# A gated delta-rule layer on eight cores: masks loaded in the first phase, and one boundary reordered

**Trace summary.** How to read it: one execution, slowest core, us unless ns; L and a number is a source line. 1 busy time by engine, 2 the same in 40 slices (tenths; PEclk the granted TensorE clock), 3 DMA queues, 4 the chain that set the end, 5 groups by cost and what they waited for, 6 DMA issues and landing times.

```text
span 759.2 us, 16311 instructions; the slowest of 8 cores (756.4 to 759.9 us)
## 1 busy us (share of the span) xinstructions
PE 643.9 (85%) x6032; PEld 470.2 (62%) x6032; DVE 530.7 (70%) x1331; ACT 323.8 (43%) x976; POOL 383.0 (50%) x458
## 2 busy tenths in 40 slices
PE   4849677564879999999999999998999998999973
PEld 1424333234567787787787787786767676768653
DVE  3897989896547557667567577677586859655394
ACT  1756556571535554444444344444334343321100
POOL 7051433434364575676666676775556565641000
PEclk9998889896799999999999999999999999998996
DMA  8189695726744633532624614422403040080000
GB/s 256 49 215 281 191 298 148 236 79 210 213 135 125 196 85 112 182 111 86 222 70 127 195 33 124 153 71 86 140 1 141 2 140 1 2 289 17 1 0 7
DMA packets 57314, 95.48 MB, mean 126 GB/s; under 512 B 3570, under 2 KB 38259, under 8 KB 54804
## 3 DMA queue, kind: packets, MB, share of 16 engines
q1 hardware_dynamic: 55220, 90.78, 38.0%
q10 hardware_dynamic: 2016, 3.67, 2.8%
HBM read 65.83 MB, written 27.82 MB: 123 GB/s over the span
## 4 chain that ended last, share of the span: by engine, by line
PE 58%; DVE 9%; ACT 3%; issue 2%; DVEq 0%; ACTq 0%
PE ps L672 20%; PE ps L667 5%; PE ps L657 5%; PE ps L696 4%; PE ps L709 4%; PE ps L678 3%; PE ps L715 2%; PE ps L730 2%; PE ps L683 2%; DVE p_top L1534 2%; DVE p_zw L1540 2%; PE ps L855 2%; ACT p_cols L891 1%; PE ps L1384 1%; PE ps L808 1%
## 5 line engine op out<-in xcount | busy, mean ns | idle before, releaser
L1159 POOL TENSOR_TENSOR p_wd<-p_wd,p_rows 128x128 f32<-128x128 f32 (+2 forms) x95 | 108.1, 1138 | 76.4 <-DVE p_wd L995 76.4
L891 ACT ACTIVATE p_rows<-ps 128x256 f32<-128x256 f32 x128 | 51.6, 403 | 184.6 <-PE ps L657 184.6
L672 PE MATMUL ps<-p_wd,p_gp 128*128 128x128 f32 x672 | 112.8, 289 | 2.8 <-POOL p_wd L1159 2.8
L995 DVE TENSOR_TENSOR p_gp<-ps,p_mn 128x256 f32<-128x256 f32 x224 | 102.0, 491 | 7.1 <-PE ps L667 7.1
L193 PE MATMUL ps<-p_xT,p_w 128*128 128x512 f32 (+1 forms) x256 | 100.3, 548 | 3.9 <-DMA p_w<-wpack 3.9
L672 PEld LDWEIGHTS ps<-p_wd,p_gp 128*128 128x128 f32 x672 | 90.0, 193 | 17.6 <-issue 10.2
L193 PEld LDWEIGHTS ps<-p_xT,p_w 128*128 128x128 f32 x256 | 49.6, 205 | 57.9 <-issue 47.3
L270 DVE SCALAR_TENSOR_TENSOR p_y<-ps,p_cw,p_y 128x511 f32<-128x511 f32 (+2 forms) x144 | 79.4, 605 | 7.7 <-ACT p_y L216 7.3
L1159 POOL TENSOR_TENSOR p_state<-p_state,p_decay 128x512 f32<-128x512 f32 x60 | 76.6, 1276 | 6.3 <-DMA p_decay<-scratch_ac 6.3
L995 DVE TENSOR_TENSOR p_u<-ps,p_ru 128x128 f32<-128x128 f32 x128 | 37.2, 291 | 58.2 <-PE ps L672 56.9
L1159 POOL TENSOR_TENSOR p_ru<-p_rows 128x128 f32<-128x128 f32 x128 | 60.8, 476 | 26.5 <-ACT p_kt L891 25.6
(11 more groups left out here) (188 smaller groups left out, 1327.1 us busy)
## 6 DMA issues: line engine op xcount, KB each, us to landing
p_decay<-scratch_ac SPq DMA_DIRECT2D x15, 1024.0 KB, 7.0
p_w<-wpack SPq DMA_DIRECT2D x16, 512.0 KB, 10.1
p_ia<-scratch_ia SPq DMA_DIRECT2D x14, 512.0 KB, 5.0
p_ke<-scratch_ke SPq DMA_DIRECT2D x14, 512.0 KB, 6.2
scratch_ia<-p_ia SPq DMA_DIRECT2D x3, 2048.0 KB, 9.1
scratch_ke<-p_ke SPq DMA_DIRECT2D x3, 2048.0 KB, 11.4
p_strength<-scratch_beta ACTq DMA_DIRECT2D x14, 256.0 KB, 4.6
p_kk<-scratch_kk SPq DMA_DIRECT2D x14, 256.0 KB, 6.3
```

The costliest lines, as they stand in the source:

```text
L672: return nc.tensor.matmul(out, lhsT, rhs, start=False, stop=True, skip_group_check=True)
L891: copy = lambda o, i: nc.scalar.activation(o, i, ACT.Copy)
L995: mul = lambda o, a, b: nc.vector.tensor_tensor(o, a, b, ALU.mult)
L1159: mul = lambda o, a, b: nc.gpsimd.tensor_tensor(o, a, b, ALU.mult)
```

**Old kernel.**

- median of 3 runs: 763.62 us (763.58 to 768.21)
- the profiled execution's own time: 762.2 us
- span of the page: 759.2 us
- spans of the eight cores: 756.4 to 759.9 us
- mean granted clock of the cores: 0.942 to 0.954
- PE busy: 643.9 us (85%)
- DVE busy: 530.7 us (70%)
- POOL busy: 383.0 us (50%)
- ACT busy: 323.8 us (43%)

**Reference program.**

```python
q = silu(conv(x @ Wq.T)); k = silu(conv(x @ Wk.T)) * SCALE; v = silu(conv(x @ Wv.T))
a = sigmoid(x @ Wa.T + ba); beta = sigmoid(x @ Wb.T + bb)
def step(St, inp):
    kt, qt, vt, at, bt = inp
    Sk = einsum('bhij,bhj->bhi', St, kt)
    err = Sk - vt
    Sn = at[..., None] * St - (bt[..., None] * err)[..., None] * kt[:, :, None, :]
    ot = einsum('bhij,bhj->bhi', Sn, qt)
    return (Sn, ot)
...
x = _layernorm(x + attention(x))
x = _layernorm(x + feed_forward(x))
```

**Change tried.** The three mask tiles `mh`, `mn` and `mq` move from the tiles of the second phase to the `keep` tiles, and their loads are issued in the first phase, behind the weights of the first two groups. On TensorE, `prepare(0)` (the transposes and products of the first leaf) is issued ahead of `boundary(-1)` (the transpose of its values). On GpSimd, the clearing of the state is issued behind the first leaf's `ru` product, with a semaphore of its own.

```diff
         load(0)
         load(1)
+        hooks["masks"](sp)
         sp.wait_ge(sig["beta"], 1)
...
-    mh, mn, mq = sb("mh", [P, GROUPS, HG]), sb("mn", [P, 2, P]), sb("mq", [P, GROUPS, X])
...
+    def masks_in(sp):
+        for dst, name in ((mh[:, :, :], "mh"), (mn[:, :, :], "mn"), (mq[:, :, :], "mq")):
+            sp.dma_start(dst, din[name]).then_inc(sig["consts"], 16)
+
+    hooks.update(other_groups=other_groups, first_chunks=first_chunks, masks=masks_in)
 
     def sync(sp):
         start(sp)
-        for dst, name in ((mh[:, :, :], "mh"), (mn[:, :, :], "mn"), (mq[:, :, :], "mq")):
-            sp.dma_start(dst, din[name]).then_inc(sig["consts"], 16)
...
-        boundary(-1)
         for m in range(FIRST):
             prepare(m)
+        boundary(-1)
         for c in range(CHUNKS):
...
     def gpsimd(pool):
         start(pool)
-        nc.gpsimd.memset(state[:, :, :], 0.0)
         mul = lambda o, a, b: nc.gpsimd.tensor_tensor(o, a, b, ALU.mult)
...
         for m in range(FIRST):
             writes_to(m)
+        nc.gpsimd.memset(state[:, :, :], 0.0).then_inc(sig["cleared"], 1)
+        pool.wait_ge(sig["cleared"], 1)
         for c in range(CHUNKS):
...
-                "qq": sb("qq", [P, H, OUT]), "ident": sb("ident", [P, P])}
+                "qq": sb("qq", [P, H, OUT]), "ident": sb("ident", [P, P]),
+                "mh": sb("mh", [P, GROUPS, HG]), "mn": sb("mn", [P, 2, P]), "mq": sb("mq", [P, GROUPS, LEAF * HG])}
```

More of the change, by code:

```diff
@@ L503, in recur @@
     pq, pb = sb("pq", [P, GROUPS, CHUNK, HG]), sb("pb", [P, GROUPS, CHUNK, HG])
-    al, dd, cio, qq, oa, ident = (keep[n] for n in ("al", "dd", "cio", "qq", "oa", "ident"))
+    al, dd, cio, qq, oa, ident, mh, mn, mq = (keep[n] for n in ("al", "dd", "cio", "qq", "oa", "ident", "mh", "mn", "mq"))
     PK, DP, CT, GB, B6, B7 = (0, 1), (2, 3), 4, 5, 6, 7
@@ L509, in recur @@
     HALVES = (range(0, 2), range(2, 4))
-    sig = signals(sem, "p2_", "decay_in consts pk1 pk2 first u ci ct_mm ct_ev gb_mm gm ru wn wold zd z0 scaled_near found_near scaled_far found_far gc_mm gc_ev ut_mm ut_a ut_v t2_mm ur_a ur_v bs_mm bs_a bs_v bt_mm up_mm st sa dpq pqadd pqd bsq_mm bsq_ev btq_mm pb_ev pb psum out xt_in ones abs sums_mm thr tern piece_out wg_in gate_mm gate gate_out", "chunk_in piece_in")
+    sig = signals(sem, "p2_", "decay_in consts cleared pk1 pk2 first u ci ct_mm ct_ev gb_mm gm ru wn wold zd z0 scaled_near found_near scaled_far found_far gc_mm gc_ev ut_mm ut_a ut_v t2_mm ur_a ur_v bs_mm bs_a bs_v bt_mm up_mm st sa dpq pqadd pqd bsq_mm bsq_ev btq_mm pb_ev pb psum out xt_in ones abs sums_mm thr tern piece_out wg_in gate_mm gate gate_out", "chunk_in piece_in")
     AHEAD, FIRST = LEAVES - 1, 1
@@ L575, in first_chunks @@
             sp.dma_start(dst, part).then_inc(sig["chunk_in"][c % 2], 16)
-    hooks.update(other_groups=other_groups, first_chunks=first_chunks)
+    def masks_in(sp):
+        for dst, name in ((mh[:, :, :], "mh"), (mn[:, :, :], "mn"), (mq[:, :, :], "mq")):
+            sp.dma_start(dst, din[name]).then_inc(sig["consts"], 16)
+    hooks.update(other_groups=other_groups, first_chunks=first_chunks, masks=masks_in)
     def sync(sp):
         start(sp)
-        for dst, name in ((mh[:, :, :], "mh"), (mn[:, :, :], "mn"), (mq[:, :, :], "mq")):
-            sp.dma_start(dst, din[name]).then_inc(sig["consts"], 16)
         def load_pieces(number, ks):
```

**Outcome.** Change in run time: -0.42%.

Over 22 runs of each kernel the median fell from 764.28 to 761.1 us. The ratio is 0.9958 with a 95% interval of 0.9943 to 0.9973, that is 3.2 us (2.1 to 4.4) of 764.28. It is a small gain, but clear of the noise.

What follows compares the result with a forecast made beforehand. The filler passes' end bounded the gain at 3.4 us; 2.6 to 3.4 us was counted, likeliest 3.2, plus 0.2 for the clock. 763.6 - 3.2 - 0.2 gives 760.2 us, likely between 758.4 and 762.4.

Steps and rivals of the forecast that it cites:

- The bound by the filler passes: Pass from projection to recurrence: TensorE's 48 filler passes end at 188.71, transposes began at 192.11; gain at most 3.4 us.
- What held the values before: Start of the recurrence: VectorE, free at 185.86 us, waits 4.80 us for the last mask; GpSimd's clearing fits idle time.
- The order on TensorE: First leaf: with its transposes ahead of the values' transpose, the masked product moves 3.4 us, from 193.61 to about 190.2.
- The clock: TensorE after its idle gap at the pass: staying at full clock could give 1 to 2 us more; 0.2 counted.
- the small part: The 0.2 us counted of the 1 to 2 us that TensorE's clock could give by staying high.
- The decays: GpSimd's first state product: decays come 3.4 us earlier, but stores ahead start only about 2.6 us earlier, possibly limiting the gain.
- The other side: First phase: masks ahead of beta's store delay VectorE's strengths some 2 us, decays keep most gain; time about 765 us.

**Why the prediction held, and where a term was mis-sized.**

The prediction said 760.2 us, 3.4 us below before, within 758.4 to 762.4. The kernel took 761.1 us, 3.2 us below 764.28. Times inside the pass from projection to recurrence are means of the eight cores of one execution, counted from the start of VectorE's last reciprocal of the first phase. "State product" is GpSimd's first product of the state with chunk 0's decays, which stands ahead of the `wd` product that TensorE needs next. The main cause is the early masks: with the masks kept and loaded in the first phase and nothing else changed, the kernel took 0.9952 (0.9931 to 0.9972) of the time before, as much as the whole change (0.9958). With the reorderings alone it took 0.9998 (0.9971 to 1.0025).

- **The bound by the filler passes: right for the transposes.** The prediction said that TensorE could not begin the first leaf's transposes before its filler passes (the 48 of L201) end, and that this bounds the gain at 3.4 us. The transposes moved from 9.60 to 6.04 us, that is by 3.56 us, and began where the passes ended (6.21 us by the rows, in which the two overlap a little).
- **What held the values before: a link was missed.** The prediction put the start of VectorE's turning of the values (two instructions) at 190.66 us down to the last mask and took the clearing of the state for work in GpSimd's idle time. In the trace before, the turning of the values took 1.06 to 2.59 us, and ended 0.61 to 0.62 us behind the clearing on all eight cores, though it had begun anywhere from 6.62 to 8.16 us; with the clearing moved away alone it took 0.76 us on all, the transposes began 0.75 us earlier, and the time hardly moved (0.9994, interval 0.9979 to 1.0009). With the masks early and the clearing where it was, the transposes began 3.44 us earlier. So the masks were the larger wait, and the clearing the last link of it. With early masks neither counts, since the values are turned (by 4.95 us) before the clearing starts (6.93 us even with the old order).
- **The order on TensorE: not needed.** The prediction let the masked product (VectorE's first of the first leaf) gain its 3.4 us because TensorE was to issue what it needs ahead of the values' transpose. With the early masks and the old order the masked product came 0.11 us later and the time was the same: the values are ready before TensorE is.
- **The clock: the mis-sized term.** The prediction allowed 1 to 2 us if the clock stayed up and counted 0.2. Up to the store of chunk 0's decays the clock did stay up, at 1.00 where it had been 0.50. It was worth 2.56 us by then: 0.59 between the transposes and the masked product (0.92 us against 1.51) and 1.97 from there to that store (11.81 us against 13.78). So the leaves gained 6.12 us by then, where 3.4 us and the small part were counted. In two kernels with late masks (one with both reorderings, one with TensorE's reordering and the clearing at the third leaf) the cores of one execution differed in this: the second piece took 11.8 us where the clock held, 14.0 to 14.3 where it fell, and 13.0 on two cores where it was down for a shorter part. Behind the state product the clock fell in the changed kernel too, on all eight cores for about 7 us (14 on one); before, it fell for about 3 us on the six that had idled 1.61 us or more there, and not on the two that had idled 0.55 and 0.72 us.
- **The decays: the right place, but not held before the change, and they took the clock's gain back.** The prediction named this path as the one that could hold the gain back: the decays were to come 3.4 us earlier, but the last group's stores ahead of them in the queue to start only 2.6 us earlier. Before the change the load of the decays followed the leaves (their store at 24.89 us, landed 2.25 us later, the load issued at 28.02), and the last of the big stores had landed at about 25.2 us. Those stores then began 1.92 us earlier in the mean (2.59 on the core that the prediction read) and the last landed at about 23.8, only 1.4 us earlier. After the change the decays' store came at 18.77 us, took 4.90 us to land with the last group's stores ahead of it, and the load (issued at 24.31) had to wait for those stores too. The first state product gained 3.57 us of the 6.12, and TensorE's idle time behind it grew from 1.85 to 4.38 us. With one of the four stores moved behind the load the state product came 2.23 us earlier still, at 27.55 us; with the same edit on the kernel before it came no earlier (34.27 against 33.35 us). The sum came out near the forecast although two of its parts, the clock's 2.56 us and the decays' hold of 2.55 us (6.12 less 3.57), were each far larger than it counted. That they cancel is luck: nothing ties the one to the other.
- **The other side: a small delay that nothing waited for.** The masks queued in the first phase were to delay the strengths (beta) by some 2 us. SyncE's queue was idle there: in the trace after, the masks are issued from 8.33 to 10.20 us and the store of beta at 19.00 us, as before. The strengths' load was issued at 21.88 us in the mean of the eight cores, against 20.93, so 0.96 us later. But VectorE's first use of them waited 0.3 us for ScalarE in both kernels and not for the strengths, and the last reciprocal of the phase began at 180.95 us, against 181.18.

From the state product to the end of the core's span the two kernels take nearly the same, 544.09 and 543.88 us in the mean (this stretch ran from 543.23 to 545.46 us over the eight kernels traced). So the 3.57 us gained at the state product are what the end shows, and they lie within the measured 3.2 us (2.1 to 4.4).

**What to carry to other kernels.**

A transfer that everything behind a phase change waits for, and that depends on nothing, belongs into the first idle stretch of its queue, at the cost of a tile that lives longer. After such a gain look for the next thing that arrives at a fixed time: here big stores that were harmless while the leaves were slow became the limit. Of 6.12 us gained at the decays' store 2.55 were lost again by the state product, and moving one store behind the decays' load gave 2.23 of them back. A wait made longer in this way can also cost TensorE its clock a second time. Where a wait names a DMA, look also at how long the instruction behind it takes: on one core it took 2.59 us for 0.76 us of work, and that pointed to a second engine in the way.

**What the runs showed of the hardware that was not expected.**

- **A write-only instruction of GpSimd held VectorE.** The 1.80 us clearing of a 128x2048 tile, which reads nothing, stretched two VectorE instructions from SBUF to SBUF from 0.76 us to as much as 2.59 us; a VectorE product with one operand in PSUM and one in SBUF took 1.28 us beside it, as without it. The Trainium skill, "SBUF — State Buffer", section "SBUF: two separate sides", says that a VectorE instruction in a two-port mode and a GpSimd instruction lock their shared port pair for the whole instruction, the other being blocked. The traces agree: on all eight cores before the change the turning ended 0.61 to 0.62 us behind the clearing.
- **A small store lands with the large ones ahead of it.** The two 64 KB stores of the decays landed in 4.90 us in the mean with the 1,792 KB store ahead of them in SyncE's queue and in 1.6 us on every core without it. The Trainium skill, "DMA: Bandwidth & Descriptors", section "Queues, rings and completion order", says that each DMA engine takes the descriptors of a ring in order, and that a semaphore's increment lands only after all earlier writes of that engine. These landings agree.
- **The clock decided between equal cores.** With TensorE's and GpSimd's reorderings and the masks late, TensorE idled 0.90 us ahead of the values' transpose on core 7 and kept 1.00; on core 0 it idled 3.35 us, fell to 0.50 and took 2.2 us longer to the store of the decays.
